# Key loads, divisions, batch 1's scaling and value projections placed elsewhere in a fused attention and expert kernel

## The diff under test

- `PROJECTED_AT` goes from fills 6 to 31 to fills 17 to 32 of the last group, the bias from fills 0 to 3 to fills 12 to 15, the copy of the first expert weights with it; the inversions of denominators go from fill 32 to 22, the divisions from fill 4 to 16.
- Loads of a stack issue their three query parts first, then the key parts. The keys of the second half count on a semaphore of their own, which TensorE waits for only ahead of unit 8.
- VectorE scales and normalises batch 1 alone, ahead of measuring batch 3; batches 2 and 3 get their statistics afterwards, and batch 3 is normalised at fill 6 of group 0's reading. ScalarE's square roots and table load are placed accordingly.
- The two value pieces of a batch alternate with the next batch's two transpositions.
- The third pair of expert rows is loaded ahead of the gathering of the last batch's results.

```diff
--- before.py
+++ after.py
@@ -130,13 +130,15 @@
 
 
 
-PROJECTED_AT = (6, 11, 16, 21, 26, 31)
+PROJECTED_AT = (17, 20, 23, 26, 29, 32)
+BIAS_AT = 12
 PEELED = 9
 RECIPROCAL_IN, MULTIPLY_IN, PROJECT_IN = 2, 6, 8
 
 
 
 PIECES_FIRST = 7
+LAST_NORMALISED_AT = 6
 LATE_PIECES = tuple(k * 19 // 10 for k in range(9 * (B - 1) - PIECES_FIRST))
 
 
@@ -333,6 +335,7 @@
         s_rt, s_gap, s_gap_exp, s_mask, s_count, s_meta, s_owner, s_weights = [sem("s_" + n) for n in (
             "rt", "gap", "gap_exp", "mask", "count", "meta", "owner", "weights")]
         s_load = [sems(f"s_load{i}_") for i in range(2)]
+        s_late_keys = sems("s_late_keys")
         s_chunk = sem("s_chunk")
         s_read = sem("s_read")
         s_negated = sem("s_negated")
@@ -364,7 +367,8 @@
 
         block = ctx.enter_context(nc.Block())
         CONST = 5 * 16
-        GROUP_LOAD = 7 * 16
+        GROUP_LOAD = (7 * 16, PARTS * 16)
+        LATE_KEYS = (PARTS + 1) * 16
         STORED = ((2 * PARTS - 1) * 16, PARTS * 16)
 
         def projected(b, s):
@@ -454,18 +458,21 @@
                         sp.dma_start(mine[:, k * HD:(k + 1) * HD, cols],
                                      split[b % 2][:, s, k % PARTS, cols]).then_inc(done, 16)
 
+            def keys_of(par, hf):
+                return s_late_keys[par] if hf else s_load[par][0]
+
             def load(g, hf):
 
                 par = g % 2
                 lo = hf * HALF
-                done = s_load[par][hf]
-                for i in range(PARTS):
-                    rows = slice(i * PARTS * HD, (i + 1) * PARTS * HD)
+                parts = [slice(i * PARTS * HD, (i + 1) * PARTS * HD) for i in range(PARTS)]
+                for i, rows in enumerate(parts):
                     sp.dma_start(qs[par][rows, hf, :, :],
                                  q_split[g, :, i * HD:(i + PARTS) * HD, lo:lo + HALF]
-                                 .rearrange("h r t -> r h t")).then_inc(done, 16)
+                                 .rearrange("h r t -> r h t")).then_inc(s_load[par][hf], 16)
+                for rows in parts:
                     sp.dma_start(ks[par][rows, hf, :, :],
-                                 k_split[g, :, :, lo:lo + HALF].rearrange("h r t -> r h t")).then_inc(done, 16)
+                                 k_split[g, :, :, lo:lo + HALF].rearrange("h r t -> r h t")).then_inc(keys_of(par, hf), 16)
                 if g:
                     load_alibi(g, hf)
 
@@ -473,7 +480,7 @@
 
                 lo = hf * HALF
                 sp.dma_start(ks[g % 2][ROW_ONE:ROW_MAX, hf, :, :].bitcast(u16),
-                             alibi[g, :, :, lo:lo + HALF]).then_inc(s_load[g % 2][hf], 16)
+                             alibi[g, :, :, lo:lo + HALF]).then_inc(keys_of(g % 2, hf), 16)
 
 
             for hf in range(2):
@@ -612,9 +619,9 @@
             for q in range(2):
                 load_pair(Count(q))
             place_results(G - 1, 1)
+            load_pair(Count(2))
             gather_results(B - 1)
-            for q in range(2, 4):
-                load_pair(Count(q))
+            load_pair(Count(3))
             store_reciprocals(B - 1)
             spread_reciprocals(B - 1)
             with sp.Fori(1, PAIRS // 4) as i:
@@ -832,11 +839,10 @@
             act.wait_ge(s_bias, 1)
             for s in range(2):
                 take_first(0, s)
+            deviations(1, 1, 2)
             for s in range(2):
                 take_first(1, s)
             copy_logits(0)
-            deviations(1, 1, B)
-            nc.scalar.activation(warm[:, 1:2], warm[:, 0:1], ACT.Exp).then_inc(s_warm, 1)
             take_values(0)
 
 
@@ -849,13 +855,18 @@
                               ).then_inc(s_negated, 1)
 
             for b in range(1, B):
+                if b > 1:
+                    take_values(b - 1)
+                if b == 3:
+                    negate_maxima(0, 0)
                 copy_tokens(b)
                 copy_logits(b)
+                if b == 1:
+                    deviations(2, 2, B)
+                    nc.scalar.activation(warm[:, 1:2], warm[:, 0:1], ACT.Exp).then_inc(s_warm, 1)
                 for s in range(2):
                     take_later(b, s)
-                take_values(b)
-                if b == 2:
-                    negate_maxima(0, 0)
+            take_values(B - 1)
 
 
             def take_out(g, hf):
@@ -1011,18 +1022,19 @@
             variances(0, 0, 1)
             scales(0, 0, 1)
             normalise(0)
-            for b in range(1, 3):
-                measure(b)
+            measure(1)
+            variances(1, 1, 2)
+            measure(2)
             for s in range(2):
                 split_first(0, s)
-            measure(3)
-            variances(1, 1, B)
-            scales(1, 1, B)
+            scales(1, 1, 2)
             normalise(1)
             for s in range(2):
                 split_first(1, s)
-            for b in range(2, B):
-                normalise(b)
+            measure(3)
+            variances(2, 2, B)
+            scales(2, 2, B)
+            normalise(2)
             dve.wait_ge(s_const, CONST)
 
 
@@ -1201,6 +1213,8 @@
                 nc.vector.tensor_tensor(mine, src, mine, ALU.add).then_inc(s_res, 1)
 
             for i in range(FILLS):
+                if i == LAST_NORMALISED_AT:
+                    normalise(B - 1)
                 read_chunk(0, i)
             join_maxima(0)
 
@@ -1215,13 +1229,13 @@
                         next(choosing if g < COUNT_GROUP else placing, None)
                     if (g, i) == (COUNT_GROUP, COUNT_AT):
                         take_counts()
-                    if i == 32 and g and g % NHG == 0:
+                    if i == 22 and g and g % NHG == 0:
                         invert(g // NHG - 1)
-                    if i == 4 and g > NHG and g % NHG == 2:
+                    if i == 16 and g > NHG and g % NHG == 2:
                         divide(g // NHG - 1)
-                    if not ahead and i < B:
-                        add_bias(i)
-                    if not ahead and i == B:
+                    if not ahead and BIAS_AT <= i < BIAS_AT + B:
+                        add_bias(i - BIAS_AT)
+                    if not ahead and i == BIAS_AT + B:
                         dve.wait_ge(s_weights, 3 * E * 16)
                         dve.wait_ge(s_owner, 1)
                         dve.wait_ge(s_score, exps_of(G - 2, UNITS - 1))
@@ -1344,6 +1358,9 @@
 
                 for b in range(1, B):
                     for i in range(2):
+                        if b > 1:
+                            value(b - 1, i)
+                            yield
                         transpose_tokens(b, i)
                         yield
                     route(b)
@@ -1352,9 +1369,9 @@
                         for i in range(2):
                             project(b, s, i)
                             yield
-                    for i in range(2):
-                        value(b, i)
-                        yield
+                for i in range(2):
+                    value(B - 1, i)
+                    yield
 
 
             def chunk(g, i):
@@ -1362,7 +1379,9 @@
                 u, h, heads = CHUNKS[i]
                 qt, kh, n, _ = max_unit(u)
                 if h == 0 and u in (0, 4):
-                    pe.wait_ge(s_load[g % 2][u // 4], g // 2 * GROUP_LOAD + GROUP_LOAD)
+                    pe.wait_ge(s_load[g % 2][u // 4], (g // 2 + 1) * GROUP_LOAD[u // 4])
+                if h == 0 and u == 8:
+                    pe.wait_ge(s_late_keys[g % 2], (g // 2 + 1) * LATE_KEYS)
                 wait_bank(pe, "chunk", g, i)
                 for k in range(heads):
                     last = nc.tensor.matmul(ps[:, bank_of("chunk", g, i), k * n:(k + 1) * n],
```

## The computation

```python
xn = layernorm(x)
q, k, v = heads(xn @ Wq + bq), heads(xn @ Wk + bk), heads(xn @ Wv + bv)   # 16 heads of 8
attn = q @ k.T / sqrt(8) + alibi            # -slope[h] * (T - 1 - key)
p = softmax(where(causal, attn, min))
a = (p @ v) @ Wo + bo
top_vals, top_idx = top_k(xn @ Wr, 2)       # 8 experts
combine = scatter(softmax(top_vals), top_idx)
f = sum_e combine[e] * (silu(xn @ Wg[e]) * (xn @ Wu[e])) @ Wd[e] / sqrt(12)
out = x + a + f
```

## The kernel as it stood

| | |
|---|---|
| times of three runs | 723.58, 726.27, 727.0 us |
| median | 726.27 us |
| profiled execution, its own time | 724.15 us |
| its span | 722.4 us |
| TensorE busy | 675.4 us (93%) |
| VectorE busy | 566.7 us (78%) |
| ScalarE busy | 421.7 us (58%) |
| GpSimd busy | 315.2 us (44%) |
| DMA moved | 79.13 MB, mean 110 GB/s |
| mean granted TensorE clock | 0.97 |

### Profiler output for the unedited kernel

One profiled execution on the slowest core, in us unless ns is written; L12 is line 12 of the kernel. 1 busy time (PEld: TensorE's weight loads), 2 busy tenths in 40 slices (PEclk: granted clock), 3 DMA queues, 4 the chain that ended last, 5 costly groups with the idle time before them and its releaser, 6 DMA issues.

```text
span 722.4 us, 17506 instructions
## 1 busy us (share of the span) xinstructions
PE 675.4 (93%) x5560; PEld 418.9 (58%) x5561; DVE 566.7 (78%) x1761; ACT 421.7 (58%) x876; POOL 315.2 (44%) x446
## 2 busy tenths in 40 slices
PE   8599999999999999999999999989899999999970
PEld 7465344344344344434344434345899999999970
DVE  6877999999999988989988989961576666666635
ACT  4276777777777777767777777757323333333320
POOL 2251563563233675565565565441233333333330
PEclk9699999999999999999999999989999999999995
DMA  8680664563644443555443534312522222222219
GB/s 199 169 217 2 134 134 94 181 132 92 192 114 116 131 116 99 145 133 132 126 117 98 143 85 133 132 41 44 105 45 51 50 48 55 44 50 53 48 34 348
DMA packets 115108, 79.13 MB, mean 110 GB/s; under 512 B 59697, under 2 KB 99121, under 8 KB 114913
## 3 DMA queue, kind: packets, MB, share of 16 engines
q1 hardware_dynamic: 108368, 65.00, 36.9%
q0 software_dynamic: 4608, 9.71, 4.1%
q10 hardware_dynamic: 2064, 3.58, 1.7%
HBM read 45.00 MB, written 32.84 MB: 108 GB/s over the span
## 4 chain that ended last, share of the span: by engine, by line
PE 75%; DMA 7%; POOL 6%; issue 4%; DVE 3%; ACT 2%; SPq 2%; DVEq 0%; POOLq 0%; ACTq 0%
PE ps L1368 16%; PE ps L1506 16%; PE ps L1415 15%; PE ps L1397 15%; PE ps L1516 8%; POOL prob_sb L735 3%; DMA weights<-in_L_attn_x 2%; PE ps L1315 2%; DMA xn_all<-routed 2%; DMA qs<-mt 1%; ACT prob_sb L875 1%; POOL slots L715 1%; PE ps L1302 1%; DMA row_meta<-slots 1%; PE ps L1429 1%
## 5 line engine op out<-in xcount | busy, mean ns | idle before, releaser
L875 ACT ACTIVATE prob_sb<-ps 128x512 f32<-128x512 f32 (+1 forms) x608 | 305.9, 576 | 114.9 <-PE ps L1397 88.8
L1145 DVE CUSTOM_DVE_ANT_0 junk<-ps,causal_sb 128x256 bf16<-128x256 f32 (+3 forms) x512 | 220.3, 484 | 33.2 <-PE ps L1368 29.5
L1397 PE MATMUL ps<-qs,ks 103*128 103x128 bf16 (+4 forms) x1152 | 225.4, 275 | 2.5 <-DMA qs<-mt 1.3
L1368 PE MATMUL ps<-ks,qs 75*128 75x512 bf16 (+3 forms) x768 | 224.0, 329 | 2.3 <-DMA ks<-alibi_parts 1.7
L1415 PE MATMUL ps<-prob_sb,vs 128*32 128x512 f32 (+3 forms) x1536 | 157.8, 498 | 5.4 <-POOL prob_sb L735 5.3
L735 POOL TENSOR_SCALAR_AFFINE_SELECT prob_sb<-prob_sb 128x512 f32<-128x512 f32 x128 | 86.2, 686 | 175.6 <-ACT prob_sb L875 175.6
L1150 DVE TENSOR_REDUCE mx<-ps 128x1 f32<-128x512 f32 x256 | 157.8, 680 | 5.4 <-PE ps L1368 5.0
L1368 PEld LDWEIGHTS ps<-ks,qs 75*128 75x128 bf16 x768 | 70.1, 98 | 125.5 <-DVE mx L1150 44.1
L1506 PE MATMUL ps<-row_out_all,qs 128*128 128x128 f32 x1136 | 138.6, 275 | 2.8 <-DVE qs L1179 2.7
L1397 PEld LDWEIGHTS ps<-qs,ks 78*128 78x128 bf16 (+1 forms) x1152 | 100.8, 98 | 65.9 <-ACT prob_sb L875 10.3
L1506 PEld LDWEIGHTS ps<-row_out_all,qs 128*128 128x128 f32 x1136 | 132.5, 192 | 3.5 <-DVE qs L1179 3.2
(11 more groups left out here) (145 smaller groups left out, 406.0 us busy)
## 6 DMA issues: line engine op xcount, KB each, us to landing
qs<-q_split SPq DMA_DIRECT2D x96, 96.0 KB
ks<-k_split SPq DMA_DIRECT2D x96, 96.0 KB
results<-ot SPq DMA_DIRECT2D x32, 256.0 KB, 2.4
slots<-padrow SPq DMA_DIRECT2D x9, 520.0 KB, 7.7
row_x<-slots SPq DMA_DIRECT2D x144, 32.0 KB
q_split<-attn SPq DMA_DIRECT2D x10, 256.0 KB, 3.6
weights<-in_L_ffn_Wg SPq DMA_DIRECT2D x8, 256.0 KB
weights<-in_L_ffn_Wu SPq DMA_DIRECT2D x8, 256.0 KB
```

The costliest lines, as they stand in the source:

```text
L875: nc.scalar.activation(prob[u % PROBS][:, h:h + heads, 0:n], ps[:, score_bank(g, j), 0:heads * n].rearrange("p (c t) -> p c t", c=heads), ...
L1145: ins = nc.vector.tensor_tensor_reduce(out=junk[bank][:, k * n:(k + 1) * n], in0=src, in1=causal_sb[:, HALF - n:HALF], scale=1.0, scalar=N ...
L1368: last = nc.tensor.matmul(ps[:, bank_of("chunk", g, i), k * n:(k + 1) * n], qs[g % 2][0:ROW_MAX, qt // QT, h + k, (qt % QT) * P:(qt % QT + ...
L1397: last = nc.tensor.matmul(ps[:, score_bank(g, j), k * n + lo - q0:k * n + hi - q0], ks[g % 2][0:rows, kt // QT, h + k, (kt % QT) * P:(kt % ...
```

## Expected

The prediction took TensorE to bound the kernel nearly everywhere. Its terms, 7 (head) + 2.5 (divisions) + 0.5 (projections) + 1 (keys) + 2 (expert rows) = 13 us, took 726.3 to 713.3 us, range 706.5 to 719.5.

## On the chip

Slower: a run takes 1.2% more time than it did.

The changed kernel took 732.93 us, the median of 4 runs (731.24 to 735.78), beside 725.97 us for the kernel before in the same comparison. The ratio is 1.0115, 95% interval 1.0079 to 1.0151: slower by 1.2%, where 713.3 us had been forecast. The profiled execution spans 732.2 us, against 722.4.

A forecast was written before the change was run, and what follows sets the result against it.

The forecast's parts named there:

- The change is worth the TensorE idle time and slow-clock time that it takes out.: Whole kernel: TensorE bounds it nearly everywhere, so removing its idle and slow-clock time gives the gain, 13 us in all.
- The divisions, moved off GpSimd's selections, give 2.5 us.: TensorE's products waited 5.3 us for GpSimd's selections in four places; three, probably the divisions, would go: 2.5 us saved.
- The head gives 7 to 8 us.: Start: batch 1 ready near 22 us, clock probably up, first bank of maxima about 30 us; 8 us saved, 7 taken.
- strongest way to the other side: Transfers and VectorE's reads hold the early stage, giving the head back; late projections lengthen the last group 3 us: about 729.
- The late keys take 1 us.: Waits on keys: the late keys' own semaphore takes at most the 1.7 us waited there; 1 us taken.
- The expert rows give 2 us.: Expert weights: loading pair 2 while the last results are under way takes the 2.7 us wait; 2 us taken.
- The bias starts no later, and that stall stays.: Last group: VectorE has no banks to read before the bias, so the stall stays; later projections give perhaps 0.5 us.

## Looking back

### Why the prediction was wrong

The forecast was 713.3 us, faster by 13 us; the kernel took 732.9 us. **The main cause of the slowdown is the move of the inversions of the denominators from fill 32 to fill 22, which the forecast gave no term at all.** At fill 22 VectorE reaches the inversion before the denominators have been fetched: it waited 7.2 us for them in three places, since their transfer is issued behind the next group's maxima. TensorE waited behind VectorE, and its clock fell to 1.2 GHz after two of the three waits. The three stretches of TensorE's work around these waits grew by 10.8 us together, from 49.6 to 60.3 us; against the changed kernel with the inversions put back it is 12.5 us. Made alone in the kernel before, this edit gave 736.2 us (ratio 1.0129, 1.0054 to 1.0205); taken out of the changed kernel, it gave 725.7 us; and with the inversion left at fill 22 and only its transfer issued earlier, 725.0 us.

The profiled spans, cut at marks that both kernels have, say where the rest of the forecast went. The start, up to the first scores, gave 0.1 us for a forecast of 7. The divisions cost 1.2 us where 2.5 us were to be saved, and the last group became 1.5 us longer where it was to be 0.5 us shorter. Only the expert matmuls gave more than forecast, 4.3 us for 2.

Point by point:

- *"The change is worth the TensorE idle time and slow-clock time that it takes out."* This is the step that failed, and it put the inversions at nothing. It counted the waits of the trace before and asked of each whether it goes. A moved operation also has inputs of its own, and whether they are there at the new place was not asked, although the order of SyncE's stream shows it: denominators behind the placing of maxima.
- *The divisions, moved off GpSimd's selections, give 2.5 us.* Half right. Their old places, as supposed, accounted for three of the four waits on GpSimd: those stretches fell from 11.93 to 10.80 us, 3.4 us in all. But at fill 16 the 2.06 us of a division stand among VectorE's reads of 0.68 us each. In the kernel before, the weight loads of the maxima pass, which run ahead of its matmuls, already waited for these reads, 44.1 us in 68 places, so there was little slack. TensorE now stood for 1.2 us behind each division, and the three stretches there grew by 4.6 us. Net +1.2 us in the changed kernel. With the inversions back the clock fell after two of the divisions as well, and then putting the divisions back took 4.4 us off the stretches. From the waits of the kernel before:

```profile
PEld ps L1368 <- DVE mx L1150: 44.1, 68, 0.8
```

- *The head gives 7 to 8 us.* Right up to the first bank of maxima, which came 6.5 us earlier (batch 1's transpositions at 21.49 us for a forecast of "near 22"). The clock did not stay up: from 25 to 30 us it was at 0.50 as before. Then, in the profile of the changed kernel, all of it was given back: from first bank to first scores the same work took 35.9 us instead of 29.5, with 4.1 us idle instead of 1.4 and a mean clock of 0.86 instead of 0.94. The forecast named this as its strongest way to the other side, but laid it on transfers and VectorE. The part that a run shows is the alternation of values with transpositions, by which TensorE waits for ScalarE's copies: with values in their old order, and the inversions back, it was idle for 1.9 us there, against 4.1 to 4.5 us in four profiles with the alternation. The time was 722.1 us against 725.7 us, with intervals that only just part. Not every execution gives all of the head back: with the inversions put back, and with their transfer issued earlier, the first scores began at 65.6 and 65.5 us, 2.4 to 2.5 us ahead of the kernel before. Why the clock falls where it does in this stage, and why the stage ends anywhere between 63 and 72 us in five profiles with batch 1 scaled first, and at 68.0 and 70.9 us in two with the old order, stays open.
- *The late keys take 1 us.* The step holds, and its size was nearer 1.7 us. The two waits on keys lay in two of the three stretches with an inversion, those of groups 8 and 12. With the inversions put back at fill 32 and all else changed, these two took 15.99 and 15.80 us, where the kernel before has 16.91 and 16.54: 1.7 us less together, as much as the waits had been. The changed kernel hides this gain, since the inversions lengthen the same stretches. The semaphore was not tried alone. The waits in the kernel before:

```profile
311.35 0.39 PE L1368 MATMUL ps<-ks,qs 75*128 75x512 bf16 x1 [1.04 <-DMA ks<-alibi_parts]
...
419.15 0.39 PE L1368 MATMUL ps<-ks,qs 75*128 75x512 bf16 x1 [0.67 <-DMA ks<-alibi_parts]
```

- *The expert rows give 2 us.* Right, and more: the third pair's rows were issued 0.4 us after the last results' store instead of 5 us after, TensorE no longer had its waits of 2.7 us for expert weights and 0.7 us on VectorE a little later, and the expert matmuls took 192.65 us instead of 196.92, 4.3 us less. The five profiles with this part of the change have 192.7 to 193.6 us there, the two without it 196.4 and 196.9. It was not tried alone. The order of the store and the loads after, and before:

```profile
517.54 0.35 SPq L518 DMA_DIRECT2D results<-ot  x1
517.94 2.94 SPq L612 DMA_DIRECT2D row_x<-slots  x4
```

```profile
504.19 0.35 SPq L511 DMA_DIRECT2D results<-ot  x1
...
509.14 2.11 SPq L605 DMA_DIRECT2D row_x<-slots  x4
```

- *The bias starts no later, and that stall stays.* Right, but the stall grew. In the last group VectorE has no banks to read, so fill 12 comes as early as fill 0. The four additions began 0.6 us ahead of the last transposition of maxima, before 0.8 us, and TensorE's longest wait on GpSimd there went from 2.1 to 3.1 us. The group was forecast 0.5 us shorter and became 1.5 us longer, 31.2 us with 3.5 us idle and a mean clock of 0.84, before 29.8 us with 2.7 us idle at 0.89. So about half of it is idle time and half the clock. With the same places, but the denominators fetched earlier, it took 29.3 us at a clock of 0.94. What the projections' places did by themselves was not tried.

The additions of the last group show what they do to GpSimd. From the timeline after:

```profile
484.95 5.16 DVE L1207 TENSOR_TENSOR vall<-vall,bo_row 128x1024 f32<-128x1024 f32 x4
...
487.76 1.27 POOL L690 CAST mt<-row_x 16x128 bf16<-16x128 f32 x1
489.11 1.28 POOL L692 TENSOR_TENSOR row_x<-row_x,mt 16x128 f32<-16x128 f32 x1
490.45 0.63 POOL L695 CAST mt<-row_x 16x128 bf16<-16x128 f32 x1
...
492.56 1.51 PE L1434 MATMUL ps<-prob_sb,vs 128*32 128x384 f32 x8 [3.07 <-POOL prob_sb L742]
```

GpSimd's first cast (L690) took 1.27 us beside the additions, with a mean of 0.35 us over its 32 instances. The second (L695, mean 0.29 us) took 0.63 us just behind them, beside VectorE's copies of weights. The Trainium skill, "SBUF — State Buffer", section "SBUF: two separate sides", says that VectorE and GpSimd share one pair of ports as an exclusive lock, and that a VectorE instruction with two SBUF inputs can hold it for its whole length against a GpSimd operation that reads SBUF. The trace agrees: the additions have two SBUF inputs and last 1.35 us each on average, and 1.27 us is about the length of one.

The 1.13 us that each division cost at fill 4 is what the change set out to save, and it is the smaller price: the same division at fill 16 cost 1.5 us, and 3.1 us where the clock fell.

### What to carry to other kernels

Before an operation is moved to an earlier slot, look up when its inputs arrive and behind what their transfer is queued; the engine that runs ahead of the data pays for everyone who waits on it, and an earlier transfer may cost nothing. A slot that is free of one contention has a price of its own: compare the slack of the engine there (here TensorE's weight loads waited up to 0.8 us for VectorE's reads already) with the stall that is avoided. A gain at the head is real only if it is still there at the next common mark, so cut both traces at common marks and sum.

### What the runs showed of the hardware

In the group stretches TensorE's clock fell behind short waits, and not behind each of them. After 2.1 us of waiting in group 8 of the changed kernel it ran at 0.50 from 307.5 to 314 us, while after 2.5 us in group 4 the clock stayed at 1.00. With the inversions back it fell after a wait of 1.2 us in two groups and held after the same wait in a third. So the stall of an inversion cost 2.7 us where the clock held (18.74 us less the 16.09 with the inversions back), and 4.9 us in each of the two places where it fell (20.90 less 15.99, and 20.70 less 15.80). The Trainium skill, "TensorE: Matmul & The Clock Gate", Part 1, describes the two levels of 1.2 and 2.4 GHz, set by recent activity. The granted clock of these windows agrees with the two levels: 0.50 in the stretch from 307.5 to 314 us, and 1.00 in that group before the wait.

Executions of one kernel differed more than a single stretch of it did: the kernel before took from 722.7 to 731.1 us over 25 runs, and the stretches with a division came out alike to 0.02 us in different executions wherever the clock held. Small effects show in stretches sooner than in times.
